# Flamingo block on one core: five conv heads reordered, four heads' Toeplitz rows read from a padded input

## The edit

The host pads the taps to rows of 384, so the Toeplitz rows of heads 0 to 3 are read straight from the input as the kernel's first transfer; Z still serves heads 4 to 15. D of those four heads is added by VectorE, as D times an antidiagonal of ones (a new constant). The rows of x are transposed in four groups of four, at heads 0, 1, 3 and 4, one row per PSUM half bank. The statistics of rows 12 to 15 move from VectorE to ScalarE (`row_moments`), those of rows 8 to 11 to behind head 0's products, and three casts move from VectorE to ScalarE. GpSimd takes products of heads 2 to 4 between the reciprocal roots. ScalarE takes the squares of heads 7 to 15 one step earlier (`t + 5` in place of `t + 4`), ahead of the normalise of a row.

```diff
...
 TERNARY = (13, 14, 15, 20, 21, 22)
 DVE_SUM = 256
 EARLY = 10
+ROW_STEPS = (0, 1, 3, 4)
 GU_BANKS, Y_BANKS = (2, 5), (3, 4)
 UP_BANKS = ((0, 1), (3, 4))
 DOWN_BANKS = ((2, 5), (0, 1), (3, 4), (6, 7))
...
                 src = bass.AP(Z.tensor, 384 * 4 * c, [[1, 128], [384, 4], [1, 256]])
                 sp.dma_start(T[:, 4 * c:4 * c + 4, :], src).then_inc(toep[c], 16)
 
+            sp.dma_start(T[:, 0:4, :], bass.AP(ssm.tensor, 0, [[1, 128], [384, 4], [1, 256]])).then_inc(toep[0], 16)
             sp.dma_start(dsb[:, :], ssmD.unsqueeze(1)).then_inc(s.ssm, 16)
-            sp.wait_ge(s.zk_set, 1)
-            sp.dma_start(zk[:, 127:383], ssm).then_inc(s.ssm, 16)
+            sp.dma_start(zk[:, :], ssm).then_inc(s.ssm, 16)
+            sp.dma_start(cf[:, C_ANTI:], constf[:, C_ANTI:]).then_inc(s.anti, 16)
+            sp.dma_start(dall[:, :], ssmD.unsqueeze(0).to_broadcast([128, NH0])).then_inc(s.anti, 16)
             rows_in(0)
             sp.dma_start(ident, constf[:, C_ID:C_ID + 128]).then_inc(s.ident_in, 16)
             sp.wait_ge(s.zk_d, 1)
             sp.dma_start(Z, zk[:, :]).then_inc(s.zk_out, 16)
             rows_in(1)
-            sp.wait_ge(s.zk_out, 16)
-            toeplitz_in(0)
             rows_in(2)
             rows_in(3)
             context_in(1)
+            sp.wait_ge(s.zk_out, 16)
             toeplitz_in(1)
             context_in(2)
-            sp.dma_start(cf[:, C_ID + 128:], constf[:, C_ID + 128:]).then_inc(s.const, 16)
+            sp.dma_start(cf[:, C_ID + 128:C_ANTI], constf[:, C_ID + 128:C_ANTI]).then_inc(s.const, 16)
             toeplitz_in(2)
             context_in(3)
             toeplitz_in(3)
...
 
             squares(0)
             squares(1)
-            for c in range(5):
-                if c < 4:
-                    act.wait_ge(s.rstd1, 4 * c + 4)
-                    for t in range(4 * c, 4 * c + 4):
-                        normalise(t, s.xn1)
-                if c >= 1:
-                    for u in (2 * c - 2, 2 * c - 1):
-                        act.wait_ge(s.x_xp, u + 1)
-                        nc.scalar.activation(QT[:, :, 2 * u:2 * u + 2, :].rearrange("p k t n -> p t k n"),
-                                             bank(6 + u % 2).rearrange("p (t k n) -> p t k n", t=2, k=DK), ACT.Copy).then_inc(s.x_T, 1)
-                        if u == 1 or u == 4:
-                            squares((2, 3)[u // 4])
+            def rows_normalised(c):
+                act.wait_ge(s.rstd1, 4 * c + 4)
+                for t in range(4 * c, 4 * c + 4):
+                    normalise(t, s.xn1)
+
+            def rows_copied(c):
+                for t in range(4 * c, 4 * c + 4):
+                    act.wait_ge(s.x_xp, t + 1)
+                    nc.scalar.activation(QT[:, :, t, :], bank(6 + t % 2)[:, 256:512].rearrange("p (k n) -> p k n", k=DK),
+                                         ACT.Copy).then_inc(s.x_T, 1)
+
+            def row_moments(c):
+
+                act.wait_ge(x_in[c], 16)
+                for t in range(4 * c, 4 * c + 4):
+                    nc.scalar.activation(XN[:, t, :], X[:, t, :], ACT.Copy, scale=-1.0 / D,
+                                         accum_out=mv[:, t, 0:1]).then_inc(s.moments, 1)
+                act.wait_ge(s.moments, 4)
+                for t in range(4 * c, 4 * c + 4):
+                    nc.scalar.activation(XN[:, t, :], X[:, t, :], ACT.Square, bias=mv[:, t, 0:1],
+                                         accum_out=mv[:, t, 1:2]).then_inc(s.moments, 1)
+
+            rows_normalised(0)
+            rows_copied(0)
             act.wait_ge(s.small, 16)
             nc.scalar.activation(tg[:, :], gt[:, :], ACT.Tanh).then_inc(s.tg_ready, 1)
+            squares(2)
+            rows_normalised(1)
+            squares(3)
+            rows_copied(1)
+            row_moments(3)
+            squares(4)
+            rows_normalised(2)
+            rows_copied(2)
+            squares(5)
+            act.wait_ge(s.ident_in, 16)
+            act.wait_ge(s.const, 16)
+            for dst, lo in ((identb, C_ID), (trib, C_UP), (placeb, C_K4)):
+                nc.scalar.activation(dst, cf[:, lo:lo + 128], ACT.Copy)
+            rows_normalised(3)
+            squares(6)
+            rows_copied(3)
 
             def shared_parts(g):
 
...
                 nc.scalar.activation(shu[:, g % 2, :], bank(UP_BANKS[g % 2][1]), ACT.Copy).then_inc(s.sh_copied, 1)
 
             for t in range(NT):
-                if t + 4 < NT:
-                    squares(t + 4)
+                if 7 <= t + 5 < NT:
+                    squares(t + 5)
                 if t < NT - 2:
                     act.wait_ge(s.rstd2, t + 1)
                     normalise(t, s.xn2)
...
             tr = nc.tensor.transpose
             pe.wait_ge(s.ident_in, 16)
 
-            def transpose_rows(u):
-
-                pe.wait_ge(s.xn1, 2 * u + 2)
-                if u >= 2:
-                    pe.wait_ge(s.x_T, u - 1)
-                for t in range(2):
-                    for k in range(DK):
-                        ins = tr(bank(6 + u % 2)[:, (2 * t + k) * 128:(2 * t + k + 1) * 128],
-                                 XN[:, 2 * u + t, k * 128:(k + 1) * 128], ident)
+            def transpose_row(t):
+
+                pe.wait_ge(s.xn1, t + 1)
+                if t >= 2:
+                    pe.wait_ge(s.x_T, t - 1)
+                for k in range(DK):
+                    ins = tr(bank(6 + t % 2)[:, 256 + k * 128:256 + (k + 1) * 128], XN[:, t, k * 128:(k + 1) * 128], ident)
                 ins.then_inc(s.x_xp, 1)
 
             def conv(h):
...
                 pe.wait_ge(s.kv_sq, h + 1)
                 if h % 4 == 0:
                     pe.wait_ge(toep[h // 4], 16)
+                    pe.wait_ge(s.first_d, 1)
                 if h >= 2:
                     pe.wait_ge(s.prod_raw, h - 1)
                 p = 3 * (h % 2)
...
             def token_sum(t):
 
                 pe.wait_ge(s.prod_ready, t + 1)
-                if t == 0:
-                    pe.wait_ge(s.x_T, NT // 2)
+                if t + 1 in ROW_STEPS:
+                    pe.wait_ge(s.x_T, 4 * ROW_STEPS.index(t + 1) + 4)
                 if t >= 2:
                     pe.wait_ge(s.res1, t - 1)
                 if t >= 6:
...
                     pe.wait_ge(s.xn2_T, EARLY)
                     pe.wait_ge(s.prod_raw, NT - 1)
                     logits(0, EARLY).then_inc(s.lg_ready, 1)
-                for u in ((0, 1, 2, 3), (4, 5, 6, 7))[h] if h < 2 else ():
-                    transpose_rows(u)
+                if h in ROW_STEPS:
+                    c = ROW_STEPS.index(h)
+                    if c >= 2:
+                        pe.wait_ge(s.res1, h - 1)
+                    for t in range(4 * c, 4 * c + 4):
+                        transpose_row(t)
                 if h >= 1:
                     token_sum(h - 1)
             def shared_down(g):
...
             pool.wait_ge(s.memsets, 1)
             done = [0]
 
+            def chained(ins):
+                ins.then_inc(s.pool, 1)
+                done[0] += 1
+                pool.wait_ge(s.pool, done[0])
+
             def rsqrt(lo, n, wait, value, signal, shifted=False, added=False):
 
                 pool.wait_ge(wait, value)
...
                 tt(shift[:, lo:lo + n], shift[:, lo:lo + n], rstd[:, lo:lo + n], ALU.mult).then_inc(signal, n)
 
 
+            def rsqrt_of_moments(c):
+
+                lo = 4 * c
+                pool.wait_ge(s.moments, 8)
+                chained(nc.gpsimd.tensor_scalar(rstd[:, lo:lo + 4], mv[:, lo:lo + 4, 1], 1.0 / D, LN_EPS, ALU.mult, ALU.add))
+                chained(tt(rstd[:, lo:lo + 4], rstd[:, lo:lo + 4], mhalf[:, lo:lo + 4], ALU.pow))
+                tt(shift[:, lo:lo + 4], mv[:, lo:lo + 4, 0], rstd[:, lo:lo + 4], ALU.mult).then_inc(s.rstd1, 4)
+
             def products(h):
 
                 pool.wait_ge(ctx_in[h // 4], 16)
...
 
             rsqrt(0, 4, s.ln1_stats, 1, s.rstd1, True)
             products(1)
-            for c in range(1, 4):
-                rsqrt(4 * c, 4, s.ln1_stats, c + 1, s.rstd1, True)
+            rsqrt(4, 4, s.ln1_stats, 2, s.rstd1, True)
+            products(2)
+            products(3)
+            rsqrt(8, 4, s.ln1_stats, 3, s.rstd1, True)
+            products(4)
+            rsqrt_of_moments(3)
             for h in range(NT):
-                if h + 2 < NT:
+                if 4 < h + 2 < NT:
                     products(h + 2)
                 if h % 2 and h >= 3:
                     rsqrt(h - 3, 2, s.ln2_stats, h - 1, s.rstd2, True)
...
             def shared_product(g):
                 pool.wait_ge(s.sh_copied, g + 1)
                 tt(shs[:, g, :], shs[:, g, :], shu[:, g % 2, :], ALU.mult).then_inc(s.sh_h, 1)
-
-            def chained(ins):
-                ins.then_inc(s.pool, 1)
-                done[0] += 1
-                pool.wait_ge(s.pool, done[0])
 
             shared_product(0)
             pool.wait_ge(s.exp_r, 1)
...
```

(43 more changed lines are left out.)

## What the kernel has to compute

```python
def _L0_xattn_ref(k, v, q, ssm_kernel, D, head_dim):
    B, HD, L = k.shape
    H = HD // head_dim
    fft_size = 2 * L
    k_ = k.reshape(B, H, head_dim, L)
    v_ = v.reshape(B, H, head_dim, L)
    q_ = q.reshape(B, H, head_dim, L)
    kv = jnp.einsum('bhil,bhjl->bijhl', k_, v_)
    kv_f = jnp.fft.rfft(kv, n=fft_size)
    kernel_f = jnp.fft.rfft(ssm_kernel, n=fft_size)
    y = jnp.fft.irfft(kv_f * kernel_f, n=fft_size)[..., :L]
    out = y + kv * D[None, None, None, :, None]
    out = jnp.einsum('bijhl,bhil->bjhl', out, q_)
    ...
x = x + jnp.tanh(g_xattn[0]) * _L0_xattn_ref(ctx_2048, ctx_2048, _layernorm(x, axis=-1), L0_xattn_ssm_kernel, L0_xattn_D, 8)
x = x + jnp.tanh(g_ffn[0]) * _L0_ffn_ref(_layernorm(x, axis=-1), ...)
x = x + jnp.tanh(g_xattn[1]) * _L1_xattn_ref(_layernorm(x, axis=-1), ctx_2048, ...)
x = x + jnp.tanh(g_ffn[1]) * _L1_ffn_ref(_layernorm(x, axis=-1), ...)
```

## Baseline

| | before |
|---|---|
| median of 3 runs | 592.71 us |
| profiled execution: time, span | 593.26 us, 591.4 us |
| TensorE matmul busy | 537.9 us, 91% |
| VectorE busy | 439.6 us, 74% |
| ScalarE busy | 311.8 us, 53% |
| GpSimd busy | 255.6 us, 43% |
| mean granted TensorE clock | 0.982 of full |
| first conv matmul starts | 14.31 us |
| last conv matmul ends (of 16 heads) | 95.18 us |

### Its profile

The page is one execution under the profiler, slowest core; times in us unless marked ns, Lnnn a source line. Parts: engine busy times, 40 slices in busy tenths (PEclk is TensorE's granted clock), DMA queues, the critical chain, the costliest instruction groups (busy, mean ns, idle before and its releaser), DMA issues.

```text
span 591.4 us, 11446 instructions
## 1 busy us (share of the span) xinstructions
PE 537.9 (91%) x3836; PEld 413.4 (70%) x3867; DVE 439.6 (74%) x1014; ACT 311.8 (53%) x948; POOL 255.6 (43%) x343
## 2 busy tenths in 40 slices
PE   0899899969999979789999998899999999999996
PEld 0677678638989955457677877678777888875554
DVE  4799997797565427699689899998678764457764
ACT  2711212512556545347779755677765775435542
POOL 3867882176656606523147536684444331000000
PEclk9999998898999999889999999999999999999999
DMA  7993001633877754501011000010000000000011
GB/s 217 358 310 90 33 22 45 168 108 100 229 237 225 197 140 125 167 0 51 1 30 35 10 1 10 28 37 2 1 2 0 2 1 2 1 0 19 28 37 62
DMA packets 41776, 46.27 MB, mean 78 GB/s; under 512 B 13038, under 2 KB 34872, under 8 KB 41720
## 3 DMA queue, kind: packets, MB, share of 16 engines
q1 hardware_dynamic: 37512, 34.66, 18.8%
q0 software_dynamic: 3792, 10.36, 7.2%
q10 hardware_dynamic: 416, 0.53, 0.4%
HBM read 33.06 MB, written 12.48 MB: 77 GB/s over the span
## 4 chain that ended last, share of the span: by engine, by line
PE 68%; DVE 19%; ACT 6%; issue 4%; DMA 4%; DVEq 0%; ACTq 0%
PE PS L955 7%; PE PS L838 7%; PE PS L694 6%; PE PS L1036 5%; PE PS L926 4%; PE PS L935 4%; PE PS L892 3%; PE PS L890 3%; PE PS L946 3%; PE PS L846 3%; PE PS L1050 3%; PE PS L909 3%; PE PS L713 2%; DVE WE L1549 2%; ACT WE L616 2%
## 5 line engine op out<-in xcount | busy, mean ns | idle before, releaser
L616 ACT ACTIVATE WE<-PS,R 128x128 f32<-128x128 f32 x256 | 90.0, 377 | 74.0 <-DVE R L1668 73.8
L1265 POOL TENSOR_TENSOR WE<-WE 64x512 f32<-64x512 f32 x22 | 37.0, 1680 | 77.0 <-PE PS L926 55.8
L694 PE MATMUL PS<-AR 128*128 128x336 f32 (+1 forms) x192 | 51.4, 419 | 18.9 <-DMA AR<-Z 14.3
L1229 POOL DMA_INDIRECT XN<-Xn,tok x47 | 45.2, 962 | 31.8 <-PE PS L822 26.2
L694 PEld LDWEIGHTS PS<-AR 128*128 128x128 f32 x192 | 36.3, 196 | 30.4 <-issue 21.0
L616 ACT ACTIVATION_READ_ACCUMULATOR WE<-PS,R 128x1 f32 x256 | 55.1, 215 | 0.0
L1180 POOL TENSOR_TENSOR AR<-CT 128x224 f32<-128x224 f32 (+6 forms) x105 | 47.3, 489 | 11.4 <-PE PS L694 11.4
L838 PE MATMUL PS<-XN,CW 128*128 128x128 f32 x376 | 50.7, 278 | 1.4 <-issue 0.6
L926 PE MATMUL PS<-AR,WE 128*128 128x128 f32 x352 | 46.4, 275 | 4.3 <-ACT WE L616 2.2
L838 PEld LDWEIGHTS PS<-XN,CW 128*128 128x128 f32 x376 | 45.7, 191 | 3.6 <-DVE CW L1488 1.9
L1668 DVE TENSOR_REDUCE R<-PS 128x4 f32<-128x512 f32 x64 | 41.1, 683 | 9.0 <-PE PS L909 8.3
(11 more groups left out here) (218 smaller groups left out, 1263.2 us busy)
## 6 DMA issues: line engine op xcount, KB each, us to landing
YG<-XN SPq DMA_DIRECT2D x47, 128.0 KB
X<-in_x SPq DMA_DIRECT2D x4, 512.0 KB, 6.6
AR<-Z SPq DMA_DIRECT2D x4, 512.0 KB, 9.6
WE<-in_Wd SPq DMA_DIRECT2D x1, 2048.0 KB, 13.2
Xn<-XN SPq DMA_DIRECT2D x16, 128.0 KB, 1.7
AR<-in_Wo SPq DMA_DIRECT2D x1, 2048.0 KB, 10.4
Xm<-X SPq DMA_DIRECT2D x32, 64.0 KB
X<-Xm SPq DMA_DIRECT2D x8, 256.0 KB
```

The costliest lines, as they stand in the source:

```text
L616: ins = nc.scalar.activation(P[:, u % 2, i, :], bank(a)[:, b * 128:(b + 1) * 128], ACT.Exp, bias=nm[:, u % 2, i:i + 1], accum_out=rs[:, u ...
L694: ins = mm(dst, T[:, h, (lo - k) * 128:(lo - k + 1) * 128], kv[:, h % 2, k, n0:n0 + n], start=(k == 0), stop=(k == lo))
L1229: pool.indirect_dma_start(out=xg[:, n % 4, :], out_offset=None, in_=Xn, in_offset=bass.IndirectOffsetOnAxis(ap=tok[:, n:n + 1], axis=0)).t ...
```

## Timing with the edit

Faster: a run takes 0.87% less time than it did.

The changed kernel took 587.56 us (median of 19 runs, 585.00 to 591.43), the kernel before, beside it, 592.71 us (19 runs). The ratio is 0.9913, 95% interval 0.9892 to 0.9934: about 5.2 us, or 0.9%, faster.

A forecast was written before the change was run, and what follows sets the result against it. The convolution's end was bound by a start, then a pace. 1 to 2 us left at head 5 and about 3 us of pace made 4 to 5 of 592.7 us: 588.0 us, range 582.5 to 592.5 (8 in 10).

The forecast's parts named there:

- The pace: From head 7 on, earlier ScalarE squares cut 9.81 us per two heads to 9.06, about 3 us over eight heads.
- The start: Without the way through Z, conv 0 comes at about 10 us, head 0 on VectorE at about 17, 6 us earlier.
- The giving back: Statistics behind head 0 and transposes at heads 3 and 4 (2 us each) leave 1 to 2 us at head 5.
- The way to the other side: ScalarE's moments and casts delay rows; TensorE stands 4 us at each of heads 3 and 4, leaving about 594 us.

## Review

### Why the prediction was right, and where it was not

The prediction was 588.0 us; 587.56 us were measured, 0.9% less than before. The main cause is a pair of effects in the first sublayer that add up to 5.1 us where VectorE starts the last of the 16 convolution heads (95.21 to 90.13 us): 3.1 us from ScalarE's squares of heads 7 to 15 standing one step earlier, and 2.0 us from the new start.

**The pace: right, in mechanism and size.** The prediction said that every second head waited 0.96 us on TensorE for squares that stood behind a normalise on ScalarE, and that 9.81 us per two heads would fall to VectorE's 9.06. Measured: 9.11. With the squares alone put back in the changed kernel, the wait of 0.96 us returned and the last head started at 93.17 us instead of 90.13 us; the kernel took 591.27 us. With the squares alone moved in the old kernel it took 589.03 us against 592.53 us. This is most of the gain, from one changed index. The Trainium skill ("TensorE: Matmul & The Clock Gate", section on queue depths in "Architectural detail") says that ScalarE's queue is strictly first in, first out. The trace agrees: with the squares put back, those of head 7, whose buffer came free when TensorE ended conv 5 at about 44.2 us, ran only at 50.34 us, after a normalise that had waited 8.70 us for another engine. The Trainium skill ("Perfetto Trace Analysis", "Optimization Strategy") says that the same gap repeating on the engine that should be saturated can mean a shortage of buffers. Here the gap repeated, and no buffer was added: the order in another engine's queue closed it.

**The start: right in sum, with one step misread.** Head 0's convolution on TensorE (conv 0) was put at about 10 us and head 0 on VectorE at about 17 us, 6 us earlier; they came at 10.51 and 17.19 us, 6.1 us earlier. But the prediction said that head 0 waited in the old kernel, until 23.32 us, for rows of x. It did not: VectorE stood behind three casts, the first of which waited 2.02 us for a transfer of constants. With the casts alone moved to ScalarE head 0 started at 20.67 us. This misreading cost nothing, since what the prediction made of the rows is true of head 2: TensorE's sum over head 0's weighted products (the first token sum), which stands ahead of conv 2, waits in the old kernel for the copies of all 16 rows of x, and moving the casts alone left the time within its noise (592.45 against 593.28 us).

**The giving back: right in place, with two sizes off that nearly cancel.** Statistics of four rows of x behind head 0's products and the transposes of four rows at each of heads 3 and 4 were to eat most of the 6 us, 2 us at each of the two heads, a price for which no row was named, and to leave 1 to 2 us at head 5. Up to head 3 1.4 us of the 6.1 us were lost, for which the prediction gave no price of its own; the distances from head 3 to 4 and from 4 to 5 were 5.4 and 6.3 us against a pace of 4.55, 2.7 us together where 4 us had been put; 2.0 us were left. That the sum came out so close is in part luck. With the transposes and copies of rows 8 to 15 left out head 5 came 2.2 us earlier.

**What the prediction did not say:** the direct read of the Toeplitz rows and the new order of the rows of x paid only together. The read alone, in the old order, took 595.57 us against 593.28 us, no gain: TensorE finished conv 0 early and then stood 4.93 us for rows of x. The new order without the read put head 5 at 48.07 us, later than the 46.55 us of the old kernel, though conv 0 alone took 1.25 us longer in that execution; by the times it did not gain either, with 591.44 us against 589.03 us for the old order with the same squares. Together they put head 5 at 44.56 us.

**The way to the other side** was that moments and casts on ScalarE would hold TensorE for 4 us at each of heads 3 and 4. TensorE's token sums came about 2 us late there, behind the transposes and their copies; the larger delay did not occur. ScalarE had normalised the rows for heads 3 and 4 by 30.8 and 36.8 us, before TensorE began to transpose them at 31.84 and 38.03 us.

What stays open: how much of the 2.0 us at the start the average execution gains, as the old order has a fall of the clock in some executions (below), and the intervals of the times, some 2.5 us wide, cannot separate that.

### What to carry to other kernels

Where a wait repeats at every second step, look at what stands ahead of its releaser in the releaser's own queue: work that is ready but queued behind a waiting instruction can be moved up at no cost in work. When a stage starts earlier, follow the chain to the first place where several inputs meet; the early one pays only if the others come as early, and a gain at the first step must be read again some steps later, where the moved work now stands. A start that waits for several things is put down to the last of them; check the instructions ahead of it on the same engine as well.

### What the runs showed that was not expected

TensorE's granted clock fell in the middle of the first heads. In the old order of the rows TensorE is sparsely used between about 24.5 and 29 us. In the profiled execution with only the squares moved it was busy for 2.69 of 4.80 us there, and the granted clock then was 0.54 from 29.3 to 33.0 us: the token sum's ten matmuls took 2.37 us instead of 1.28, and head 2 came 2.3 us later. With only the casts moved the clock was 0.59 from 28.9 to 33.0 us. In the profiled execution of the old kernel it stayed at 1.00 behind the same pattern (2.53 of 4.60 us busy). So one order of work runs at full clock or close to the lower level in different executions. The Trainium skill ("TensorE: Matmul & The Clock Gate", Part 1) says that the clock has two states, 1.2 and 2.4 GHz. The traces agree so far as the stretches at 0.54 and 0.59 lie close to the lower one and the others at the upper one.

Conv 0 is slow in every kernel: its twelve matmuls took 5.58 us in the changed kernel, 6.10 us with the Toeplitz rows through Z and 4.85 us before, against 3.08 to 3.09 us for conv 1. Nothing had run on TensorE before it, and its first matmuls are the slow ones: in the changed kernel those of 336 columns took 800 ns each up to 13.6 us and 449 ns in conv 1. The granted clock in the record is 1.00 there, so the record does not show why.

Run to run the changed kernel spread from 585.00 us at a mean granted clock of 0.987 to 591.43 us at 0.977, more than the change itself is worth.
